# Two graph networks on one core: GpSimd's long sums in halves, and new places for five steps

## The diff under test

The long operations of GpSimd are each done as two halves of two tiles, and each half signals by itself; those who wait for the whole now wait for two signals. The statistics of `u` on VectorE wait for the halves one by one. Five places in the orders change: GpSimd in the first four slots, ScalarE in the slot ahead of them and in the slots of the projection, and VectorE in the first four slots (two places).

```diff
@@ -298,7 +298,7 @@
                 elif layer_of(n) == 0:
                     sp_eng.wait_ge(x_in[b], 16 * (n // ROUND + (1 if b else 0)))
                 else:
-                    sp_eng.wait_ge(S["x_ready"], upto(n - BUFS))
+                    sp_eng.wait_ge(S["x_ready"], upto(n - BUFS, 2))
                 if n >= 2:
                     sp_eng.wait_ge(S["mix_done"], upto(n - 2, T * per_tile))
                 for s in range(2):
@@ -372,7 +372,7 @@
                 if q >= -1:
                     load_swapped(j.score)
                 if j.gat_sum is not None and group_of(j.gat_sum) + BUFS < groups:
-                    sp_eng.wait_ge(S["u_added"], upto_gat(j.gat_sum))
+                    sp_eng.wait_ge(S["u_added"], upto_gat(j.gat_sum, 2))
                     load_x(group_of(j.gat_sum) + BUFS)
                 if j.gat_soft is not None and group_of(j.gat_soft) + 1 < groups:
                     sp_eng.wait_ge(S["m01_ready"], upto_gat(j.gat_soft, per_tile))
@@ -422,7 +422,7 @@
 
             def row_of(row, n):
                 l = layer_of(n)
-                return row[:, l:l + 1, :].broadcast_to([P, T, D])
+                return row[:, l:l + 1, :].broadcast_to([P, T // 2, D])
 
             def at(n, step, *of):
 
@@ -495,28 +495,36 @@
                     b = buf_of(j.norm)
                     if layer_of(j.norm) == LAYERS - 1:
                         pool.wait_ge(u_in[b], 16 * (j.norm // ROUND + 1))
-                        pool.tensor_tensor(u[:, b], u[:, b], row_of(be2_row, j.norm), ALU.add).then_inc(
-                            S["x_ready"], 1)
+                        for h in range(2):
+                            y = u[:, b, 2 * h:2 * h + 2]
+                            pool.tensor_tensor(y, y, row_of(be2_row, j.norm), ALU.add).then_inc(S["x_ready"], 1)
                         return
                     if j.q == 1:
                         pool.wait_ge(S["gain_in"], 16 * 2)
                     pool.wait_ge(S["x_scaled"], upto(j.norm))
-                    pool.tensor_tensor(xb[:, b], xb[:, b], row_of(be2_row, j.norm), ALU.add).then_inc(S["x_ready"], 1)
+                    for h in range(2):
+                        y = xb[:, b, 2 * h:2 * h + 2]
+                        pool.tensor_tensor(y, y, row_of(be2_row, j.norm), ALU.add).then_inc(S["x_ready"], 1)
 
                 def out_sum():
                     if j.gat_out is None or j.gat_out >= jobs - 1:
                         return
                     b = buf_of(j.gat_out)
                     pool.wait_ge(S["gmix_leaky"], upto_gat(j.gat_out, 2))
-                    pool.tensor_tensor(u[:, b], u[:, b], gat_room(j.gat_out), ALU.add).then_inc(S["out_added"], 2)
+                    for h in range(2):
+                        y = u[:, b, 2 * h:2 * h + 2]
+                        pool.tensor_tensor(y, y, gat_room(j.gat_out)[:, 2 * h:2 * h + 2], ALU.add).then_inc(
+                            S["out_added"], 1)
 
                 def u_sum():
                     if j.gat_sum is None:
                         return
                     b = buf_of(j.gat_sum)
-                    pool.wait_ge(S["x_ready"], upto(j.gat_sum))
+                    pool.wait_ge(S["x_ready"], upto(j.gat_sum, 2))
                     pool.wait_ge(S["x_scaled"], upto(j.gat_sum))
-                    pool.tensor_tensor(u[:, b], u[:, b], xb[:, b], ALU.add).then_inc(S["u_added"], 1)
+                    for h in range(2):
+                        y = u[:, b, 2 * h:2 * h + 2]
+                        pool.tensor_tensor(y, y, xb[:, b, 2 * h:2 * h + 2], ALU.add).then_inc(S["u_added"], 1)
 
                 def h_rows():
                     if j.mix is None:
@@ -527,9 +535,13 @@
                         pool.tensor_tensor(hb_row[:], hb_row[:], beta_tmp, ALU.add).then_inc(S["hb_ready"], 1)
                         pool.wait_ge(S["hb_ready"], 1)
                     pool.wait_ge(S["z_turned"], upto(j.mix, KD))
-                    pool.tensor_tensor(xb[:, b], xb[:, b], row_of(g1_row, j.mix), ALU.mult).then_inc(S["h_scaled"], 1)
-                    pool.wait_ge(S["h_scaled"], upto(j.mix))
-                    pool.tensor_tensor(xb[:, b], xb[:, b], row_of(hb_row, j.mix), ALU.add).then_inc(S["h_ready"], 1)
+                    for h in range(2):
+                        y = xb[:, b, 2 * h:2 * h + 2]
+                        pool.tensor_tensor(y, y, row_of(g1_row, j.mix), ALU.mult).then_inc(S["h_scaled"], 1)
+                    for h in range(2):
+                        y = xb[:, b, 2 * h:2 * h + 2]
+                        pool.wait_ge(S["h_scaled"], upto(j.mix, 2, h + 1))
+                        pool.tensor_tensor(y, y, row_of(hb_row, j.mix), ALU.add).then_inc(S["h_ready"], 1)
 
                 def mlp_deviation():
                     if j.norm is not None:
@@ -574,8 +586,8 @@
                     probabilities()
                     continue
                 if j.kind == "first":
+                    mlp_deviation()
                     spread_columns()
-                    mlp_deviation()
                     mix_deviation()
                     x_bias()
                     probabilities()
@@ -813,8 +825,8 @@
                     at(4, out_norm, slots[jobs + 7].gat_out)
                     break
                 if j.q == -1:
+                    split_high()
                     mix_norm()
-                    split_high()
                     turned_rows(0)
                     turned_rows(1)
                     exps()
@@ -883,8 +895,8 @@
                     out_norm(j.gat_out)
                 elif j.kind == "project":
                     gelus(1)
+                    ut_out()
                     gelus(2)
-                    ut_out()
                     gelus(3)
                     mlp_norm()
                     gelus(4)
@@ -1435,7 +1447,7 @@
                         elif l == 0:
                             dve.wait_ge(x_in[b], 16 * (at.pair // ROUND + (1 if b else 0)))
                         else:
-                            dve.wait_ge(S["x_ready"], upto(at.pair - BUFS))
+                            dve.wait_ge(S["x_ready"], upto(at.pair - BUFS, 2))
                         if earlier.score is not None:
                             dve.wait_ge(S["sj_ready"], upto(earlier.score))
                     pair_scores(xb[:, b], score_w[:, l], sc[:, at.pair % 2], score_b[:, l:l + 1], S["scores_in"],
@@ -1456,7 +1468,7 @@
                     if j.norm is None:
                         return
                     if h == 0:
-                        dve.wait_ge(S["h_ready"], upto(j.norm))
+                        dve.wait_ge(S["h_ready"], upto(j.norm, 2))
                     y = xb[:, buf_of(j.norm), 2 * h:2 * h + 2]
                     dve.wait_ge(S["ff_done"], upto(j.norm, 2, h + 1))
                     dve.tensor_tensor(y, ff[:, 2 * h:2 * h + 2], y, ALU.add).then_inc(S["ff_added"], 1)
@@ -1491,8 +1503,8 @@
                 def u_statistics():
                     if j.gat_stats is None:
                         return
-                    dve.wait_ge(S["u_added"], upto_gat(j.gat_stats))
-                    statistics("u", u[:, buf_of(j.gat_stats)], upto_gat(j.gat_stats), lambda t: None)
+                    statistics("u", u[:, buf_of(j.gat_stats)], upto_gat(j.gat_stats),
+                               lambda t: dve.wait_ge(S["u_added"], upto_gat(j.gat_stats, 2, t // 2 + 1)))
 
                 def last_out_sum():
 
@@ -1693,17 +1705,17 @@
                     second_pair()
                     gl_part(2)
                     mix_statistics()
+                    gl_part(3)
                     wa_columns()
-                    gl_part(3)
                     x_gain()
                     gl_part(4)
                     softmax_shift()
                     gl_part(5)
                     new_mask()
                     split_low(q + 2)
-                    gl_part(6)
                     low_rows(0)
                     low_rows(1)
+                    gl_part(6)
                     gl_part(7)
                     next_pair_scores(0, 1)
                     softmax_sums(j.score)
```

## The program it belongs to

```python
for l in range(3):                       # x: (128, 64, 256)
    scores = si[:, :, None] + sj[:, None, :] + attn_b[l]
    attn = softmax(where(mask, leaky(scores), -inf))
    h = layernorm(x + einsum('bij,bjd->bid', attn, x), g1[l], beta1[l])
    ff = gelu(h @ W1[l] + b1[l], approximate=False) @ W2[l] + b2[l]
    x = layernorm(h + ff, g2[l], beta2[l])
u = layernorm(x_in + x)
Wh = u @ W
e = where(adj > 0, leaky(s_i[:, :, None] + s_j[:, None, :]), -9e15)
out = layernorm(u + leaky(einsum('bij,bjf->bif', softmax(e, axis=1), Wh)))
```

## Where the time went without the edit

| | |
|---|---|
| median of three runs | 1383.71 us |
| the profiled execution | 1382.23 us |
| its span in the trace | 1380.4 us |
| TensorE busy (matmul) | 1342.0 us, 97% |
| VectorE busy | 1067.4 us, 77% |
| ScalarE busy | 1046.3 us, 76% |
| GpSimd busy | 682.7 us, 49% |
| TensorE busy from 0 to 20 us | 4.55 us |
| TensorE busy from 20 to 40 us | 16.45 us |
| TensorE busy from 300 to 600, 600 to 900, 900 to 1200 us | 299.05, 298.99, 298.90 us |
| TensorE busy from 1340 to 1360, 1360 to 1381 us | 18.25, 8.89 us |
| chain of waits that ended last | TensorE 92%, VectorE 2%, GpSimd 1% |

### Its profile

One profiled execution on the slowest core, in us unless ns is written; L12 is line 12 of the kernel. 1 busy time (PEld: TensorE's weight loads), 2 busy tenths in 40 slices (PEclk: granted clock), 3 DMA queues, 4 the chain that ended last, 5 costly groups with the idle time before them and its releaser, 6 DMA issues.

```text
span 1380.4 us, 25994 instructions
## 1 busy us (share of the span) xinstructions
PE 1342.0 (97%) x8986; PEld 1170.2 (85%) x8986; DVE 1067.4 (77%) x3419; ACT 1046.3 (76%) x1709; POOL 682.7 (49%) x585
## 2 busy tenths in 40 slices
PE   4999999999999999999999999999999999999986
PEld 2888888888888888898888888888888888888885
DVE  6888767778786886878878696877878778687674
ACT  3788777787787877887788787877777787787765
POOL 3243543554554364546645463365645545464654
PEclk9999999999999999999999999999999999999998
DMA  8210001021101000021210101011220000002011
GB/s 277 82 47 9 9 16 27 9 62 59 36 13 31 9 28 9 13 85 43 62 32 5 31 13 32 8 47 43 60 68 9 28 16 13 23 13 70 1 40 65
DMA packets 61872, 53.21 MB, mean 39 GB/s; under 512 B 19720, under 2 KB 59948, under 8 KB 61740
## 3 DMA queue, kind: packets, MB, share of 16 engines
q1 hardware_dynamic: 61740, 51.54, 13.0%
HBM read 30.56 MB, written 8.39 MB: 28 GB/s over the span
## 4 chain that ended last, share of the span: by engine, by line
PE 92%; DVE 2%; POOL 1%; DMA 1%; ACT 1%; issue 1%; ACTq 0%; DVEq 0%; POOLq 0%
PE ff L954 13%; PE hid L944 13%; PE ff L958 13%; PE ff L956 13%; PE hid L946 12%; PE hid L945 12%; PE big L1137 4%; PE side L1088 3%; PE big L1148 3%; PE big L1049 2%; PE side L1165 1%; DMA xb<-in_x_dram 1%; PE ff L1088 1%; PE side L1118 1%; DVE unread L1387 1%
## 5 line engine op out<-in xcount | busy, mean ns | idle before, releaser
L645 ACT ACTIVATE gh<-hid,cols 128x512 fp32r<-128x512 f32 x384 | 265.1, 690 | 254.3 <-PE hid L946 247.9
L954 PE MATMUL ff<-w2h,gh 128*128 128x256 f32 x1536 | 442.2, 288 | 3.1 <-DVE gl L1413 3.1
L958 PE MATMUL ff<-w2h,gl 128*128 128x256 f32 x1536 | 434.3, 283 | 0.0
L956 PE MATMUL ff<-w2l,gh 128*128 128x256 f32 x1536 | 432.5, 282 | 0.0
L1413 DVE TENSOR_TENSOR gl<-hid,gh 128x512 fp32r<-128x512 f32 x336 | 230.3, 687 | 111.2 <-ACT hid L646 110.7
L944 PE MATMUL hid<-hth,w1h 128*128 128x512 f32 x768 | 311.7, 406 | 3.0 <-DVE htl L1640 3.0
L954 PEld LDWEIGHTS ff<-w2h,gh 128*128 128x128 f32 x1536 | 289.6, 189 | 25.2 <-DVE gl L1413 12.8
L946 PE MATMUL hid<-hth,w1l 128*128 128x512 f32 x768 | 303.7, 395 | 0.0
L945 PE MATMUL hid<-htl,w1h 128*128 128x512 f32 x768 | 303.3, 395 | 0.0
L956 PEld LDWEIGHTS ff<-w2l,gh 128*128 128x128 f32 x1536 | 289.8, 189 | 6.3
L958 PEld LDWEIGHTS ff<-w2h,gl 128*128 128x128 f32 x1536 | 289.2, 188 | 0.0
(11 more groups left out here) (130 smaller groups left out, 2221.6 us busy)
## 6 DMA issues: line engine op xcount, KB each, us to landing
xs<-xb SPq DMA_DIRECT2D x96, 128.0 KB, 2.4
u<-in_x_dram SPq DMA_DIRECT2D x16, 512.0 KB, 4.9
xb<-in_x_dram SPq DMA_DIRECT2D x15, 512.0 KB, 3.8
out_dram<-u SPq DMA_DIRECT2D x12, 512.0 KB, 3.2
u<-in_L_gnn_W_dram SPq DMA_DIRECT2D x3, 1024.0 KB, 7.1
wh<-in_L_gnn_W_dram SPq DMA_DIRECT2D x3, 1024.0 KB, 7.1
adj_a<-in_adj_dram SPq DMA_DIRECT2D x16, 128.0 KB, 4.3
adj_t<-in_adj_dram SPq DMA_DIRECT2D x16, 128.0 KB, 2.3
```

The lines of the kernel that those rows point to most:

```text
L645: act.activation(gh[:, m % 4], hid[:, m % 2], ACT.Gelu, bias=cols[:, c:c + 1])
L954: pe.matmul(ff[:, t], gh[:, m % 4, n], w2h[:, l, m], start=(m == 0 and t % 2 == 0), stop=False, skip_group_check=True)
L956: pe.matmul(ff[:, t], gh[:, m % 4, n], w2l[:, l, m], start=False, stop=False, skip_group_check=True)
L958: a = pe.matmul(ff[:, t], gl[:, m % 4, n], w2h[:, l, m], start=False, stop=(m == M - 1), skip_group_check=True)
```

## A guess before measuring

The prediction took TensorE to bound the kernel, busy 1342.0 of 1380.4 us. Middle +0.3, prologue +0.2 and tail -0.3 summed to +0.2 us on 1383.7, thus 1383.9 us, range 1381.6 to 1386.2.

## On the chip

Run time stayed within half a per cent, up by 0.16%.

Twelve executions of the changed kernel took 1382.46 to 1387.61 us, median 1384.23 us; twelve of the kernel before, 1380.91 to 1384.21 us, median 1381.83 us. The ratio is 1.0016, with a 95% interval of 1.0009 to 1.0024: a small slowdown, about 2.2 us (0.0016 x 1382), inside the 0.2% of the forecast's middle class, and clear of the scatter.

A forecast was written before the change was run, and what follows sets the result against it.

The forecast's parts named there:

- middle class: Whole kernel: the time stays within 0.2% of the kernel before, given a chance of 0.70.
- the middle: Three places where TensorE waits for the xb reload: four GpSimd instructions replace two, reload 0.1 us later each, +0.3 us.
- the prologue: Before the first MLP: weight 1 split before the mix normalisation, first matmul at 31.9 instead of 31.76 us, +0.2 us.
- the tail: After the last MLP: statistics of u start a half earlier, about -0.3 us, though GpSimd's next step stands behind other work.
- TensorE bounds the kernel: Whole kernel: TensorE busy 1342.0 of 1380.4 us, so halving GpSimd's sums can pay only where TensorE waits.
- an earlier subtraction: Prologue, VectorE: the 1.86 us subtraction no longer meets GpSimd's long multiply, so about 1 us comes back.
- A split gap: Prologue: splitting TensorE's gap could keep its clock up, worth up to 1 us.
- The strongest way to slower: Prologue and three rounds: later weight passes 1.92 us on, reload slips 0.4 us each, 1386.8; slower by over 0.2%: 0.16.

## Afterwards

### Why the prediction was right in its range, and wrong in its terms

The prediction was 1383.9 us with no measurable change (range 1381.6 to 1386.2), as +0.3 us in the middle, +0.2 in the prologue and -0.3 in the tail, +0.2 in all. The median was 1384.23 us and the ratio 1.0016 (1.0009 to 1.0024), that is +2.2 us: within 0.2%, in the range, and yet a slowdown. That 1383.9 lies so near the median is luck: it owes 1.9 us to the base, as the first three runs of the kernel before had a median of 1383.71 and all twelve one of 1381.83.

The main cause of the measured outcome is in two parts. The first is the halves: they make GpSimd's sums end later, and with them the reload of `xb` and a VectorE step. With every order as before, the halves alone took the ratio to 1.0009 (1.0000 to 1.0017), some 1.2 us. The second is the split of weight 1 ahead of the mix normalisation on ScalarE, which makes the probabilities of the softmax late. The five orders alone, with whole sums, took the ratio to 1.0010 (1.0002 to 1.0019), some 1.4 us, and the four others alone to 1.0002 (0.9993 to 1.0011), so most of that is put down to this one. With that one order put back in the changed kernel the ratio was 1.0010 (1.0001 to 1.0019) instead of 1.0016. These intervals overlap; what carries the two parts is that the traces show both waits, and their sizes are estimates. One kernel does not fit: with the bias into `u` and the sum into `u` whole again in the changed kernel the ratio stayed at 1.0016 (1.0007 to 1.0024), so what these two sums cost in time is read from traces alone.

How far TensorE is behind is told below by the start of the same TensorE instruction in the profiled executions of two kernels.

1. *TensorE bounds the kernel, so the halves can pay only where it waits.* Right. TensorE's busy time hardly moved (1342.0 to 1340.6 us), and all the loss between 290 and 1310 us lies in a few steps at its waits.
2. *In the middle the bias sum, the sum into `u` and the reload of `xb` follow each other, each round 0.1 us later, +0.3 us in all.* The place and the sign were right, the size was not: this is the term that failed. TensorE lost 2.04 us there. A half took 1.28 to 1.32 us, not half of 2.40 plus 0.05, so the reload came 0.24 to 0.29 us later a round (in the first, 5.12 us from the start of the bias sum to the reload instead of 4.83). And a second path was not seen: in the slots that hold the graph attention's softmax, VectorE's leaky step (the leaky rectifier, two SBUF inputs) ends just after GpSimd's sum into `u`. That sum ended 0.6 us later relative to the step's start, the step took 1.44 us instead of 0.83, and the next job's first matmul came 0.6 us later too, in two of the rounds. With the bias into `u` and the sum into `u` whole again the trace's loss in the middle fell to 0.83 us, though the time did not fall.
3. *In the prologue the normalisation ends near 27.8 us, and an earlier subtraction gives back 1 us, so the first matmul comes at 31.9 us.* The chain held up: the normalisation ended at 27.32, the first matmul began at 31.67. The failing step is what was left out behind it. The sum stopped at the first matmul, while TensorE's next wait is for the probabilities, and these come after VectorE's low split of the weight, which now meets GpSimd's bias of h. With the five orders and whole sums that split took 4.49 us instead of 3.24, the probabilities started at 37.33 us instead of 35.55, and TensorE waited 2.63 us for them (with the one order alone: 4.46, 36.87 and 2.60). In the changed kernel the bias of h is in halves and the split took 3.14 us; its probabilities started at 35.78 us, and at 34.74 with the normalisation put back ahead, where the steps before it had begun 0.4 us earlier. The order also ties them to the weight: in an execution with the same prologue, where the weight landed 11.7 us after its issue instead of 11.0, they started at 37.11 us, and with the normalisation ahead and the same 11.7 us, at 35.20.
4. *A split gap could also keep the clock up, worth up to 1 us.* Not borne out. The profiled execution of the changed kernel did win 0.82 us by 50 us, with a granted clock of 0.72 instead of 0.53 from 32 to 38 us. But an execution with the very same prologue, in the kernel with the bias and the sum into `u` whole, was 2.05 us behind there. And the kernel before with the four other orders, whose probabilities start at 35.55 us as before the change, was 1.05 us ahead at a clock of 1.00. The gain belongs to an execution, not to the change.
5. *In the tail the earlier statistics give 0.3 us.* Nothing of it is seen: in the two profiled executions the changed kernel lost another 0.2 us from 1310 us to the end (from 1.22 us behind to 1.42). GpSimd's step behind the statistics stands in order behind other work there, as the prediction itself said.
6. *The strongest way to slower*: the weight lands later and the whole 1.92 us reaches the first MLP, and the reload slips 0.4 us in each round, +3.1 us in all. The two places were those that cost, the paths were only in part these. The reload slipped 0.24 to 0.29 us a round; the first matmul came no later (31.67 us instead of 31.76), and the order's cost stood behind it, at the probabilities.

The third round lost nothing near 1000 us in the kernel with the halves alone and 0.6 us in the changed one, because the leaky step there began 0.05 us before GpSimd's first half ended and took 0.43 us, where in the changed kernel it began 0.12 us after the second half had begun. What stays open: how often each of the two happens over many executions, as each kernel has one trace, and what the halves of the row gain and bias of h cost apart from the others; that was not tried.

### What to carry to other kernels

Before an operation is cut in two for an earlier signal, look for who would use the first signal: here the reload and VectorE's scores wait for both halves, so the cut only added some 0.13 us to each long sum. A sum off the critical path can still reach it twice, by the transfer that its end releases and by the VectorE instructions that cannot end beside it, so follow both. And where a prologue's time depends on the clock that an execution is granted, judge a change there by the median of many runs; a single trace gave the wrong sign here.

### What the runs showed of the hardware

- A GpSimd sum of 128 x 1024 took 2.38 to 2.40 us and one of 128 x 512 took 1.28 to 1.32: an estimate by the difference is 1.1 us for 512 elements and 0.2 us (2 x 1.30 - 2.40) for the instruction itself. Two halves back to back, which overlap a little, took 0.13 us longer than the whole (2.53 against 2.40).
- A VectorE instruction with two SBUF inputs that meets a GpSimd sum waited for the end of it: the weight's low split took 4.49 us beside a whole sum that had begun 0.07 us earlier. Between two halves it can get in: 3.06 us, and the two halves took 4.57 us instead of 2.53. At 665 us the leaky step missed the gap between the halves by about 0.1 us (by the row of the two halves the second began near 665.4; the step began at 665.52) and waited for the second half. At 996 us, in the kernel with the halves alone, it began 0.05 us before the first half ended and took 0.43 us, and the second half took 1.57 instead of 1.28 us: whichever of the two began first held up the other.
- Executions of one kernel differed by 3 to 7 us. The changed kernel took 1382.46 us with a mean granted clock of 0.997 and 1387.61 us with 0.991. After waits of 1.93 to 2.63 us for the probabilities TensorE ran at half clock from 38 to 42 us in three kernels, at a cost of some 1.5 us by the estimate from their traces.
